# Routing steps spread over four slots, rows asked for two tiles ahead of the weights, and fills one for each tile

**Trace summary.** One profiled execution on the slowest core, in us unless ns is written; L12 is line 12 of the kernel. 1 busy time (PEld: TensorE's weight loads), 2 busy tenths in 40 slices (PEclk: granted clock), 3 DMA queues, 4 the chain that ended last, 5 costly groups with the idle time before them and its releaser, 6 DMA issues.

```text
span 596.4 us, 15636 instructions
## 1 busy us (share of the span) xinstructions
PE 499.9 (84%) x3810; PEld 464.1 (78%) x3810; DVE 512.1 (86%) x2186; ACT 333.0 (56%) x814; POOL 331.7 (56%) x373
## 2 busy tenths in 40 slices
PE   4768788888888862058999999999999999999992
PEld 2657677677767651058999999999999999999992
DVE  5899999999999998146889899899989999999892
ACT  4947688777785721034555555555555555555550
POOL 3026135676767777525555555555555555655554
PEclk9987999999997975569999999999999999999997
DMA  8936744444211112669877777877777777777720
GB/s 235 258 106 191 227 134 116 135 134 154 69 47 51 56 52 74 186 181 286 258 211 202 208 216 214 237 235 226 218 229 223 232 223 211 232 217 210 202 79 1
DMA packets 92392, 104.00 MB, mean 174 GB/s; under 512 B 14035, under 2 KB 63725, under 8 KB 92304
## 3 DMA queue, kind: packets, MB, share of 16 engines
q1 hardware_dynamic: 79024, 80.13, 47.9%
q0 software_dynamic: 11120, 21.17, 10.6%
q10 hardware_dynamic: 2160, 1.70, 1.0%
HBM read 79.90 MB, written 26.56 MB: 179 GB/s over the span
## 4 chain that ended last, share of the span: by engine, by line
DVE 70%; issue 14%; DVEq 4%; POOL 3%; DMA 3%; SPq 2%; PE 1%; ACT 1%; POOLq 0%; ACTq 0%
DVE with_low L1123 8%; DVE xn L1115 8%; DVE plus_low L1143 7%; DVE with_both L1128 7%; DVE pre L783 6%; DVE xt_lo L1107 5%; DVE st L800 4%; DVE st L720 4%; DVE pay_early L791 2%; POOL scratch L551 2%; DVE result L1148 2%; DVEq L1128 2%; DMA pay_c<-scratch 2%; DVE pay_late L791 1%; DVE rest L883 1%
## 5 line engine op out<-in xcount | busy, mean ns | idle before, releaser
L568 POOL DMA_INDIRECT out<-result,out_at x182 | 182.9, 1005 | 130.3 <-DVE result L1148 94.4
L1290 PE MATMUL ps_y<-w_all,gel 128*128 x1456 | 177.0, 275 | 0.0
L1290 PEld LDWEIGHTS ps_y<-w_all,gel 128*128 128x128 f32 x1456 | 170.0, 192 | 0.0
L688 ACT ACTIVATE gel<-ps_hid,w_s 128x256 f32<-128x256 f32 x364 | 143.0, 475 | 32.0 <-PE ps_hid L1281 31.7
L551 POOL DMA_INDIRECT scratch<-pay_early,rows_at x80 | 83.0, 1037 | 92.1 <-issue 51.1
L681 ACT ACTIVATE xt_hi<-ps_xt 128x256 fp32r<-128x256 f32 x91 | 35.0, 385 | 141.3 <-PE ps_xt L1267 141.1
L1279 PE MATMUL ps_hid<-xt_hi,w_s 128*128 128x256 f32 x364 | 110.6, 304 | 0.0
L1280 PE MATMUL ps_hid<-xt_lo,w_s 128*128 128x256 f32 x364 | 102.7, 282 | 0.0
L1281 PE MATMUL ps_hid<-xt_hi,w_s 128*128 128x256 f32 x364 | 102.6, 282 | 0.0
L1128 DVE SCALAR_TENSOR_TENSOR with_both<-b_rows,pay_c,with_low 128x128 f32<-128x128 f32 x182 | 56.0, 349 | 26.0 <-DVE with_low L1123 26.0
L1115 DVE TENSOR_SCALAR xn<-pay_c 128x128 f32<-128x128 f32 x182 | 54.2, 341 | 20.0 <-DMA pay_c<-scratch 20.0
(11 more groups left out here) (169 smaller groups left out, 719.4 us busy)
## 6 DMA issues: line engine op xcount, KB each, us to landing
w_s<-w_dram SPq DMA_DIRECT2D x182, 257.0 KB
pay_c<-scratch SPq DMA_DIRECT2D x91, 133.0 KB, 2.3
xs<-in_x SPq DMA_DIRECT2D x32, 256.0 KB, 3.8
adjs<-in_adj SPq DMA_DIRECT2D x32, 256.0 KB, 4.2
out<-result,out_at POOLq DMA_INDIRECT x182
w_dram<-w_block POOLq DMA_DIRECT2D x1, 2056.0 KB, 9.5
scratch<-zeros POOLq DMA_DIRECT2D x14, 133.0 KB, 5.6
scratch<-zeros ACTq DMA_DIRECT2D x11, 133.0 KB, 3.8
```

The costliest lines, as they stand in the source:

```text
L568: pool.indirect_dma_start(out_rows, bass.IndirectOffsetOnAxis(out_at[:, t % OUT_RING, s:s + 1], 0), result[:, t % OUT_RING, s], None, boun ...
L688: last = nc.scalar.activation(gel[:, t % 2, HC * i + c], ps_hid[:, t % 2, i, c], ACT.Gelu, bias=bias[:, c:c + 1])
L1290: last = nc.tensor.matmul(ps_y[t % 2][:, s, i], gel[:, t % 2, HC * i + c, s * P:s * P + P], w2_all[:, c, bass.ds(e * P, P)], start=c == 0, ...
```

**Starting point.**

- time, median of 3: 599.19 us (599.04 to 602.18)
- the profiled execution's own time: 597.99 us
- its span: 596.4 us
- granted TensorE clock, mean: 0.939
- busy: PE, PEld, DVE: 499.9 (84%), 464.1 (78%), 512.1 us (86%)
- busy: ACT, POOL: 333.0 (56%), 331.7 us (56%)
- longest chain by engine: DVE 70%, issue 14%, DVEq 4%, POOL 3%, DMA 3%

**Computes.**

```python
def graph(x, adj, W_msg, W_upd, bias):
    a = adj.astype(x.dtype)
    h = einsum('bnf,fu->bnu', x, W_msg)
    deg = sum(a, axis=1)
    messages = where(deg[..., None] > 0, einsum('bij,biu->bju', a, h) / maximum(deg, 1.0)[..., None], 0.0)
    return relu(einsum('bnf,fu->bnu', x, W_upd) + messages + bias)

def ffn(x, gate_w, gate_b, W1, b1, W2, b2):          # E = 8, D = 128, H = 256
    xf = x.reshape(-1, D)
    probs = softmax(xf @ gate_w + gate_b)
    top2_vals, top2_idx = top_k(probs, 2)
    cw = zeros((N, E)).at[arange(N)[:, None], top2_idx].add(top2_vals)
    out = sum over e of cw[:, e] * (gelu(xf @ W1[e] + b1[e]) @ W2[e] + b2[e])
    return out.reshape(x.shape)

x = x + graph(layernorm(x), adj, ...)
x = x + ffn(layernorm(x), ...)
```

**Patch.** Six edits. A group of four slots spreads the 27 routing steps of the group before it as 7, 7, 6 and 7 in place of 9, 9, 9 and 0, with a new rule for which steps may go early in a slot. The store of the split weights goes from GpSimd's queue to SyncE's, in the loop that loads x. SyncE loads the rows of six tiles at first and then those of tile t + 2 behind the weights of tile t. VectorE normalises four tiles ahead instead of three. GpSimd issues its 14 fills one behind each of the first 14 tiles' output scatters, where it issued them in two bursts of seven once the second tile's rows had landed. ScalarE issues one fill a tile instead of two.

```diff
--- before.py
+++ after.py
@@ -53,13 +53,15 @@
 DEG = 3
 ROUTE = 27
 
-SHARES = {1: [27], 2: [18, 27], 3: [9, 18, 27], 4: [9, 18, 27, 27]}
+SHARES = {1: [27], 2: [18, 27], 3: [9, 18, 27], 4: [7, 14, 20, 27]}
 
 
 SP_FILLS = 3
 ACT_FILLS = 14
 
-ROWS_AHEAD = 3
+ROWS_AHEAD = 4
+
+ROWS_FIRST = 2
 ROWS_RING = 8
 W1_RING = 4
 OUT_RING = 4
@@ -424,6 +426,10 @@
                 load_x(k)
                 load_adj(k - X_RING + ADJ_RING)
 
+                if k == X_RING + 6:
+                    sp.wait_ge(w1_hi_ready, 1)
+                    sp.wait_ge(w1_lo_ready, 1)
+                    sp.dma_start(w1_dram.rearrange("e h c -> h e c"), w1_block[:].bitcast(F32)).then_inc(w1_stored, 16)
                 if k == X_RING + 4:
                     for c in range(HC):
                         sp.dma_start(w2_all[:, c].rearrange("h (e d) -> h e d", d=P),
@@ -468,13 +474,16 @@
             for t in range(W1_RING):
                 read_plan(t)
                 load_w1(t)
+            for t in range(W1_RING, W1_RING + ROWS_FIRST):
+                read_plan(t)
             sp.wait_ge(scattered, 16 * GRAPHS)
-            for t in range(W1_RING):
+            for t in range(W1_RING + ROWS_FIRST):
                 load_rows(t)
             for t in range(W1_RING, PTILES):
-                read_plan(t)
-                load_rows(t)
                 load_w1(t)
+                if t + ROWS_FIRST < PTILES:
+                    read_plan(t + ROWS_FIRST)
+                    load_rows(t + ROWS_FIRST)
 
             for i in range(OUT_RING):
                 sp.wait_ge(out_stored[i], 32 * len(range(i, PTILES, OUT_RING)))
@@ -535,9 +544,6 @@
                         pool.wait_ge(w1_in, 3 * 16)
                         nc.gpsimd.tensor_tensor(w1_block[:, :, H:2 * H], w1_raw[:], w1_block[:, :, 0:H].bitcast(F32),
                                                 ALU.subtract).then_inc(w1_lo_ready, 1)
-                        pool.wait_ge(w1_lo_ready, 1)
-                        pool.dma_start(w1_dram.rearrange("e h c -> h e c"), w1_block[:].bitcast(F32))\
-                            .then_inc(w1_stored, 16)
                     if k == EARLY // G - 4:
                         pool.wait_ge(w1_stored, 16)
                         nc.gpsimd.iota(pay_late[:, :, TOKEN].bitcast(I32), [[P, GRAPHS - EARLY]], base=EARLY * P,
@@ -552,15 +558,10 @@
                                                 None, bounds_check=NP * REGION - 1, oob_is_err=False)\
                             .then_inc(scattered, 16)
 
-
             pool.wait_ge(fill_ready, 1)
-            pool.wait_ge(rows_in[1], 16)
-            for first_p in range(ACT_FILLS, NP, 7):
-                _, at = nc.values_load_multi_w_load_instructions(
-                    fill_row[0:1, first_p:first_p + 7], engines=[mybir.EngineType.Pool],
-                    min_val=0, max_val=NP * REGION - SLOTS)
-                for i in range(7):
-                    fill(pool, at[i], first_p + i)
+            pool.wait_ge(plan_consts, 1)
+            _, fill_at = nc.values_load_multi_w_load_instructions(
+                fill_row[0:1, ACT_FILLS:], engines=[mybir.EngineType.Pool], min_val=0, max_val=NP * REGION - SLOTS)
 
             for t in range(PTILES):
                 pool.wait_ge(result_ready, t + 1)
@@ -568,6 +569,8 @@
                     pool.indirect_dma_start(out_rows, bass.IndirectOffsetOnAxis(out_at[:, t % OUT_RING, s:s + 1], 0),
                                             result[:, t % OUT_RING, s], None, bounds_check=TOKENS - 1,
                                             oob_is_err=False).then_inc(out_stored[t % OUT_RING], 16)
+                if ACT_FILLS + t < NP:
+                    fill(pool, fill_at[t], ACT_FILLS + t)
 
         @block.scalar
         def _(act):
@@ -695,8 +698,8 @@
                 if 0 <= t + 1 < PTILES:
                     gelu(t + 1, 0)
                     gelu(t + 1, 1)
-                for p in range(SP_FILLS + 7 + 2 * t, min(SP_FILLS + 9 + 2 * t, ACT_FILLS)):
-                    fill(act, fill_at[p - SP_FILLS], p)
+                if SP_FILLS + 5 + t < ACT_FILLS:
+                    fill(act, fill_at[5 + t], SP_FILLS + 5 + t)
 
         @block.vector
         def _(dve):
@@ -974,7 +977,7 @@
 
                 def routes_early(count):
 
-                    if second_dev is None and routed is not None and ROUTE_GROUPS[routed] == 4:
+                    if second_dev is None and not (step > 18 and takes_powers(k) == routed):
                         routes(count)
 
                 degrees(k, 1)
```

**After the run.** New time over old: 0.9883, so faster.

The changed kernel takes 593.13 us (592.02 to 594.73, four runs) against 599.91 us for the kernel before in the same comparison. The ratio is 0.9883, with a 95% interval of 0.9846 to 0.9921: faster by 4.7 to 9.2 us at 599.9. That lies 0.4 us outside the range of the prediction, on the fast side. The profiled execution's span is 590.4 us against 596.4 us.

The account below looks back on a forecast made before the run. VectorE was taken to pace the graph stage, then GpSimd's scatter and waits for rows to decide, with TensorE at 99.7 of 100 us later. Sum: -0.5 + 2.7 - 3.5 = -1.3, about 597.8 us, range 593.5 to 602.0.

Parts of the forecast that it names:

- its largest gain: First tiles after the scatter: fewer waits for rows through spread fills, plus one more normalisation ahead; 3.5 us won.
- the graph stage: Routing and scatter, paced by VectorE: spreading 27 steps over four slots removes none, only idle time; 0.5 us won.
- a later end of the scatter: GpSimd's last unbroken run of scatters starts and ends about 2.7 us later, since routing ends in the fourth slot.
- the waits for rows: VectorE's waits of 2.44 and 1.58 us after the scatter; spread fills shorten the landing, within 3.5 us won.
- the end of the program: Later VectorE and TensorE work and the last store: unchanged, so nothing in the sum.
- the prefetch: Rows asked for and normalised one tile earlier: no slack gained, but the extra normalisation fills some xt_hi waits.
- waits for xt_hi: VectorE's 1.2 us waits: one more normalisation ahead fills some of them, counted within the 3.5 us won.
- The strongest way to the other side: Fills in each tile keep DMA queues full, waits stay, scatter's end slips 5 us: 603 us; slower given 0.19.
- The weight store: Store leaving GpSimd's queue: it lies where GpSimd waits for VectorE anyway, so it saves nothing.
- the steady tiles: Later tiles, VectorE at 91 of 100 us busy and TensorE at 99.7: unchanged.

**Why the prediction was wrong.**

**The main cause.** The kernel got faster because GpSimd no longer issues its fills in bursts. Put alone into the kernel before, one fill a tile gave 593.7 us against 599.9 us, 6.2 of the 6.8 us that the whole change gained; put back alone as bursts, the fills took the changed kernel to 600.7 us. The prediction named the fills as part of its largest gain and had the direction right. Its sum was -0.5 us for the graph stage, +2.7 us for a later end of the scatter, -3.5 us for the waits for rows and nothing for the end of the program. The two profiles differ by 6.0 us instead of 1.3: the first result ends 0.42 us later (forecast: 2.2), the first result to the last takes 4.2 us less (forecast: 3.5), and the stretch behind the last result is 2.2 us shorter (forecast: 0). So two steps failed, by some 2 us each: a delay that was charged in full, and an end that was put at nothing. (599.2 - 1.3 is 597.9, not 597.8; nothing hangs on that.)

**The waits for rows: right, and a little larger than counted.** The prediction took two waits of 2.44 and 1.58 us, 4.0 us in all, and counted 3.5 us with something for the prefetch. In the kernel with the fills alone both are gone, and the first result to the ninth takes 4.2 us less; in the changed kernel it takes 3.4 us less. With the bursts, the rows of tiles 5 and 7 took 6.6 and 7.4 us from request to use. With the fills alone, the same rows are normalised 5.6 and 5.8 us after the request without a wait. SyncE's queue and VectorE there:

```profile
269.25 0.33 SPq L454 DMA_DIRECT2D pay_c<-scratch  x1
276.01 0.33 SPq L454 DMA_DIRECT2D pay_c<-scratch  x1
...
274.89 0.60 DVE L1113 TENSOR_SCALAR xn<-pay_c 128x128 f32<-128x128 f32 x2
281.83 0.59 DVE L1113 TENSOR_SCALAR xn<-pay_c 128x128 f32<-128x128 f32 x2
```

These are windows of the first tiles, of the kernel before and of the kernel with the fills alone, whose first row load comes 1.93 us later (the last two columns are the share of time that the 16 DMA engines worked, a figure that can come out above 1 here, and GB/s):

```profile
265.00:285.00 20.00, 17.04 (x147) 16.62 (x146) 14.37 (x53) 9.62 (x26) 11.50 (x18) 1.00 1.03 290
285.00:300.00 15.00, 15.00 (x131) 14.80 (x130) 13.72 (x53) 8.49 (x23) 9.30 (x10) 1.00 0.79 238
```
```profile
267.00:287.00 20.00, 20.00 (x177) 20.00 (x175) 17.44 (x66) 11.39 (x29) 11.71 (x13) 0.99 0.89 260
287.00:302.00 15.00, 15.00 (x133) 15.00 (x132) 13.77 (x53) 8.53 (x22) 11.16 (x13) 1.00 0.93 279
```

The bursts crowd the engines first (1.03) and leave them less busy afterwards (0.79); one fill a tile spreads the same bytes (0.89 and 0.93), and TensorE is busy for 20.00 of 20 us instead of 17.04. The Trainium skill says in "DMA: Bandwidth & Descriptors", section "Issuing engines are not separate DMA queues", that DMAs started by ScalarE, SyncE or GpSimd run on the same 16 DMA engines and interleave. The traces agree: GpSimd's fills held up SyncE's loads, and one burst of 14 instead of two of seven brought 6.7 us of waits. A burst also makes GpSimd's output scatters late and lets them follow each other closely; how much of the waits is due to that, no run separates.

**The last drain: missed.** The prediction held that nothing changes at the end. But the span ends with GpSimd's last drain, an instruction at the end of the program. It takes 9.03, 9.20, 9.20 and 9.04 us in the four profiled kernels with bursts (the one before, the one with only the rows asked for earlier, and the changed one with the fills put back as two bursts or as one), and 6.85, 6.74, 6.86 and 6.91 us in the four without. From the end of the last output scatter to the end of the span that is 6.2 to 6.4 us against 4.0 to 4.1 us, 2.2 us that the sum lacked. Reading the fills' registers late and in two parts did not lengthen it (6.91 us). Nor is it the landing of the last outputs: SyncE, which waits for it, went on 1.2 to 1.3 us after the last output scatter in all eight profiles. Why bursts 300 us earlier lengthen the drain is not shown by any run.

**The later scatter: it came, but most of it never reached the tiles.** The prediction put the end of the scatter 2.7 us later, because the routing of the group that starts GpSimd's last unbroken run of scatters now ends a slot later, and charged the sum with all of it. The last scatter came 2.54 us later. But the row loads, which wait for its landing, started only 1.34 us later, and the first result ended only 0.42 us later. Times from the program's start differ by up to 1.8 us between profiles whose graph stage is the same code, so a steadier start is SyncE's first load of weights, which follows the end of the routing. From there to the end of the last scatter the four profiled kernels with the routing spread over four slots take 13.5 us and the four without 10.0 to 10.1 us, 3.4 us less; to the first result it is 27.7 to 28.3 us against 26.5 to 27.7 us, on average 0.9 us less. The times can't tell that cost: with the routing spread undone the changed kernel took 591.5 us against 593.1 us, ratios of 0.9881 and 0.9883 with intervals of some 5 us.

The step that failed is that a later scatter moves all that follows by as much. SyncE asks for 2 MB of first weights before it waits for the scatter. These are the requests, the first row load and tile 0's result, of the kernel before and of the changed one:

```profile
241.93 9.27 SPq L461 DMA_DIRECT2D w_s<-w_dram  x8
254.83 5.42 SPq L454 DMA_DIRECT2D pay_c<-scratch  x5
268.12 0.61 DVE L1148 SCALAR_TENSOR_TENSOR result<-ps_y,pay_c,plus_low 128x128 f32<-128x128 f32 x2
```
```profile
241.05 9.20 SPq L467 DMA_DIRECT2D w_s<-w_dram  x8
256.17 6.01 SPq L460 DMA_DIRECT2D pay_c<-scratch  x6
268.54 0.61 DVE L1151 SCALAR_TENSOR_TENSOR result<-ps_y,pay_c,plus_low 128x128 f32<-128x128 f32 x2
```

In the kernel before, the requests ended at 251.2 us and the scatter at 252.0 us, and 2.86 us passed from the end of the last scatter instruction to the first row load. In the changed kernel the requests ended at 250.25 us, the scatter at 254.51 us, and it was 1.66 us. Windows of the kernel before and of the changed one, the 2.5 us behind the last scatter instruction:

```profile
252.00:254.50 2.50, 0.00 (x0) 0.00 (x0) 0.00 (x0) 0.00 (x0) 0.00 (x0) 0.50 0.66 246
```
```profile
254.50:257.00 2.50, 0.00 (x0) 0.00 (x0) 0.00 (x0) 0.00 (x0) 0.01 (x1) 0.50 0.08 27
```

The DMA engines were still 0.66 busy there before the change, and 0.08 after it. In all eight profiles the four with the spread need 1.6 to 1.8 us from the last scatter instruction to the first row load and 12.6 to 13.0 us from there to the first result, the four without 2.6 to 3.2 us and 13.8 to 14.4 us. That the weight loads in the queues are the reason fits these numbers and was not tried by itself.

**The graph stage** was to win 0.5 us. Neither that nor its absence is shown: SyncE's first load of weights comes at 241.05 us instead of 241.93 us, but profiles with the old routing have it anywhere from 241.93 to 243.54 us.

**The prefetch: right that it gains no slack.** Asked for one tile earlier and normalised one tile earlier, the rows alone gave a ratio of 1.0002; the waits of 2.23 and 1.70 us stood one tile later. VectorE's waits for xt_hi, what ScalarE rounds of each turned tile, ahead of the first result did shrink, as forecast, from 3.6 to 1.7 us, but the first result came no sooner after the first row load (13.81 against 13.90 us). In the profiles the last tiles are 0.63 us shorter in the changed kernel and 0.69 us with the rows alone, where their normalising is done ahead; the times don't show it.

**The strongest way to the other side did not come.** It held that fills in each tile keep the DMA queues full and the waits stay. The engines do stay busy, with a share of 0.93 from 287 to 302 us with the fills alone, but the longest wait for rows after the first result in the changed kernel was 0.42 us.

**The weight store and the steady tiles** were expected to change nothing. Tile 8's result to tile 86's takes 274.07 us against 274.27 us. The store was not tried alone; little in the sum is left for it, since the fills alone give 6.2 of 6.8 us, within an interval of some 5 us.

**What to carry to other kernels.**

In this kernel, transfers that were needed late did best issued one by one along the loop, and not in a burst when their data were ready: GpSimd's burst delayed the loads that SyncE needed next, and a deeper prefetch that moves request and use together did not help. Where a stage's end and another load end together, look at what each costs the other before charging a delay in full. Look at what ends the span, too: here an engine's last drain was 2.2 us of the gain.

**What the runs showed of the hardware that was not expected.**

GpSimd's last drain was 2.1 to 2.5 us longer in each of the four kernels in which it had issued seven or fourteen fills back to back (9.03 to 9.20 us) than in the four in which it had not (6.74 to 6.91 us), although some 300 us of other scatters lay between. Each kernel was profiled once, and the cause is open.

The time at which the graph stage reaches a point varies between kernels whose graph stage is the same code: the second group's scatter starts at 48.92 us in the kernel before and 48.91 us with the rows alone, the fourth group's at 94.71 and 96.44 us. The last scatter starts at 251.00 and 252.68 us. So shifts of under 2 us there, between two profiles, can't be read as an effect of the change.
